# Merging the small units of two head pairs into one job, in a written order, in a causal attention kernel

### Which function is being tuned?

```python
q = jnp.einsum('hkd,bsd->bhsk', q_w, X)
k = jnp.einsum('hkd,bsd->bhsk', k_w, X)
v = jnp.einsum('hkd,bsd->bhsk', v_w, X)
scores = jnp.einsum('bhqk,bhsk->bhqs', q, k) * scale
scores = jnp.where(causal, scores, -jnp.inf)
attn = jax.nn.softmax(scores, axis=-1)
attn_out = jnp.einsum('bhqs,bhsk->bhqk', attn, v)
return jnp.einsum('hdv,bhsv->bsd', o_w, attn_out)
...
x = x + _L0_attn_ref(_layernorm(x, axis=-1), ...)
x = x + _L0_ffn_ref(_layernorm(x, axis=-1), ...)
```

### What does the change do?

An exp or max unit whose columns fit twice in a bank now takes both pairs of heads in one job: four matrix multiplications, one reduction or one exponential of twice the elements. Four exp and four max units of a group go, so 40 jobs are left. The order is a written list (M max, E exp, V value piece, + carried to the next group) in place of a computed one; the list of max units is reordered. 40 is no multiple of 3: the last job of a group takes slot 1 instead of slot 0. Group 0 of batch 0 stands ahead of the loop on TensorE and ScalarE, and the loop body is groups 1 to 3 of a batch and group 0 of the next, so that carried value pieces are carried over batch borders too. The loops of VectorE, GpSimd and the DMA issuer stay as they were.

```diff
 O_STORES = HG + 1
-MAX_COST, EXP_COST = 144, 120
-VALUE_LAG = 0.09
 SLOTS = 3
...
-        EXP_UNITS = [(k, i, s) for k in range(ST) for i in range(len(spans(k))) for s in range(HG // PAIR)]
-        PIECES = [(k, i) for k in range(ST) for i in range(len(spans(k)))]
+        def shared(width):
+            return [(0, 1)] if 2 * width <= BANK else [(0,), (1,)]
+        EXP_UNITS = [(k, i, pairs) for k in range(ST) for i, (lo, hi) in enumerate(spans(k)) for pairs in shared(hi - lo)]
         EXPS = len(EXP_UNITS)
         def exp_number(k, i, s):
-            return EXP_UNITS.index((k, i, s))
-        def off_units(t):
-            return [("off", t, s, part, lo, min(lo + BANK, t * P)) for part, lo in enumerate(range(0, t * P, BANK), 1)
-                    for s in range(HG // PAIR)]
-        def diag_units(t):
-            return [("diag", t)]
-        LATE_UNITS = diag_units(4) + diag_units(6) + off_units(7) + off_units(6) + off_units(5) + off_units(4)
-        EARLY_UNITS = off_units(2) + off_units(1) + off_units(3) + diag_units(0) + diag_units(2)
+            return [n for n, u in enumerate(EXP_UNITS) if u[:2] == (k, i) and s in u[2]][0]
+        def off(t, part, *pairs):
+            lo = (part - 1) * BANK
+            return ("off", t, pairs, part, lo, min(lo + BANK, t * P))
+        def diag(t):
+            return ("diag", t)
+        LATE_UNITS = [off(7, 1, 0), off(7, 1, 1), off(7, 2, 0), off(4, 1, 0), off(6, 1, 0), off(5, 1, 1),
+                      off(5, 1, 0), diag(4), off(5, 2, 0, 1), off(7, 2, 1), off(6, 2, 0, 1), off(4, 1, 1),
+                      off(6, 1, 1), diag(6)]
+        EARLY_UNITS = [off(3, 1, 0), off(1, 1, 0, 1), off(3, 1, 1), diag(2), diag(0), off(2, 1, 0, 1)]
         MAX_UNITS = LATE_UNITS + EARLY_UNITS
         LATE = len(LATE_UNITS)
-        TURN = LATE + 2
+        TURN = LATE + 1
+        TURN_COL = BANK - P
         UNITS = len(MAX_UNITS)
...
-            return CH if u[0] == "diag" else u[5] - u[4]
-        def timed(items):
-            whole, at, found = sum(c for c, _ in items), 0, []
-            for cost, what in items:
-                found.append((at / whole, what))
-                at += cost
+            return CH if u[0] == "diag" else len(u[2]) * (u[5] - u[4])
+        ORDER_TEXT = (
+            "M0 V5.0+ E0 M1 E1 V6.0+ M2 V7.0+ E2 M3 E3 M4 E4 V0.0 E5 M5 E6 V0.1 M6 E7 M7 E8 M8 V1.0 M9 E9 M10 "
+            "V1.1 E10 M11 V2.0 E11 M12 E12 M13 E13 M14 V2.1 E14 M15 V3.0 E15 V3.1 M16 E16 M17 E17 M18 E18 M19 "
+            "V4.0 E19 ")
+        def order_of(text):
+            found = []
+            for word in text.split():
+                if word[0] == "V":
+                    found.append(("value", tuple(int(c) for c in word[1:].rstrip("+").split(".")), word[-1] == "+"))
+                else:
+                    found.append(({"E": "exp", "M": "max"}[word[0]], int(word[1:])))
             return found
-        EXP_TIMES = timed([(PAIR * (spans(k)[i][1] - spans(k)[i][0]) + EXP_COST, ("exp", e))
-                           for e, (k, i, _) in enumerate(EXP_UNITS)])
-        MAX_TIMES = timed([(PAIR * max_cols(u) + MAX_COST, ("max", m)) for m, u in enumerate(MAX_UNITS)])
-        EXP_ENDS = [at for at, _ in EXP_TIMES[1:]] + [1.0]
-        VALUE_TIMES = [((at := EXP_ENDS[exp_number(k, i, HG // PAIR - 1)] + VALUE_LAG) % 1, ("value", (k, i), at >= 1))
-                       for k, i in PIECES]
-        FRONT_TIMES = [(1 / 8, ("front", 0)), (5 / 8, ("front", 1)), (7 / 8, ("front", 2))]
-        def in_time(*lists):
-            order = [what for _, what in sorted(sum(lists, []), key=lambda o: o[0])]
-            maxima = any(what[0] == "max" for what in order)
-            found, held = [], []
-            for what in order:
-                if what[0] == "value" and maxima and (not found or found[-1][0] != "max"):
-                    held.append(what)
-                else:
+        ORDER = order_of(ORDER_TEXT)
+        FRONTS = {EXPS // 8: 0, 5 * EXPS // 8: 1, 7 * EXPS // 8: 2}
+        def last_order():
+            found = []
+            for what in ORDER:
+                if what[0] == "exp" and what[1] in FRONTS:
+                    found.append(("front", FRONTS[what[1]]))
+                if what[0] != "max":
                     found.append(what)
-                    if what[0] == "max":
-                        found, held = found + held, []
-            return found + held
-        FULL_JOBS = [(*what, at % SLOTS) for at, what in enumerate(in_time(EXP_TIMES, MAX_TIMES))]
+            return found
+        CARRIED = [what for what in ORDER if what[0] == "value" and what[2]]
+        JOBS = len(MAX_UNITS) + EXPS
+        EVEN = JOBS // SLOTS * SLOTS
+        FULL_JOBS = [(*what, at % SLOTS if at < EVEN else (at + 1) % SLOTS)
+                     for at, what in enumerate(w for w in ORDER if w[0] != "value")]
         SHORT_JOBS = [j for j in FULL_JOBS if j[0] == "exp" or j[1] < LATE or j[1] == TURN]
         LAST_JOBS = [("exp", e, e % 2) for e in range(EXPS)]
-        assert len(FULL_JOBS) == UNITS + EXPS and len(FULL_JOBS) % SLOTS == 0
+        assert len(FULL_JOBS) == UNITS + EXPS
         TAKEN = LEAD_N + NG * UNITS - (UNITS - LATE - 1) - UNITS
...
-            def attention(b, last):
-                for g in range(G):
+            def attention(b, groups, last):
+                for g in groups:
                     n = b * G + g
...
                         a.wait_ge(pv_done, ST + n * ST + user + 1)
-                        for i, (lo, hi) in enumerate(spans(k)):
-                            for s in range(HG // PAIR):
-                                number = exp_number(k, i, s)
-                                slot = [j[2] for j in (LAST_JOBS if last and g == G - 1 else FULL_JOBS)
-                                        if j[:2] == ("exp", number)][0]
-                                a.wait_ge(scores_ready, n * EXPS + number + 1)
-                                nc.scalar.activation(probs(k, slice(PAIR * s, PAIR * (s + 1)), lo, hi),
-                                                     slot_banks(slot, hi - lo), ACT.Exp).then_inc(exp_done, 1)
-                        if k == 0 and g > 0:
-                            copy_o(n - 1, g - 1, b, 1)
+                        for number, (of, i, pairs) in enumerate(EXP_UNITS):
+                            if of != k:
+                                continue
+                            lo, hi = spans(k)[i]
+                            slot = [j[2] for j in (LAST_JOBS if last and g == G - 1 else FULL_JOBS)
+                                    if j[:2] == ("exp", number)][0]
+                            a.wait_ge(scores_ready, n * EXPS + number + 1)
+                            heads = probs(k, slice(PAIR * pairs[0], PAIR * (pairs[-1] + 1)), lo, hi)
+                            nc.scalar.activation(heads.rearrange("p (s r) n -> p r s n", r=PAIR),
+                                                 slot_banks(slot, len(pairs) * (hi - lo))
+                                                 .rearrange("p r (s n) -> p r s n", n=hi - lo), ACT.Exp) \
+                                .then_inc(exp_done, 1)
+                        if k == 0 and later(n):
+                            copy_o(n - 1, (g - 1) % G, b, 1)
                         if k == SHORT - 1:
                             copy_o(n, g, b, 0)
-                copy_o(b * G + G - 1, G - 1, b, 1)
+            attention(0, (0,), False)
             with a.Fori(0, B - 1) as b:
-                attention(b, False)
-            attention(B - 1, True)
+                attention(b, range(1, G), False)
+                attention(b + 1, (0,), False)
+            attention(B - 1, range(1, G), True)
+            copy_o(NG - 1, G - 1, B - 1, 1)
...
-                to = (2 + PAIR * slot) * BANK + P
+                to = (2 + PAIR * slot) * BANK + TURN_COL
                 pe.wait_ge(max_step, turned)
...
                 if u[0] == "off":
-                    _, t, s, _, lo, hi = u
-                    return score_pair(slot, 0, KMAX, (q_ext, t), (k_ext, lo, hi), g, s)
+                    _, t, pairs, _, lo, hi = u
+                    for at, s in enumerate(pairs):
+                        mm = score_pair(slot, at * (hi - lo), KMAX, (q_ext, t), (k_ext, lo, hi), g, s)
+                    return mm
                 for s in range(HG // PAIR):
...
                     pe.wait_ge(max_loaded[g], (b + 1) * PAIR * 16)
-                k, i, s = EXP_UNITS[number]
-                score_pair(slot, 0, KFULL, (k_ext, k), (q_ext, *spans(k)[i]), g, s).then_inc(scores_ready, 1)
+                k, i, pairs = EXP_UNITS[number]
+                lo, hi = spans(k)[i]
+                for at, s in enumerate(pairs):
+                    mm = score_pair(slot, at * (hi - lo), KFULL, (k_ext, k), (q_ext, lo, hi), g, s)
+                mm.then_inc(scores_ready, 1)
...
-            def attention(b, last):
-                for g in range(G):
+            def attention(b, groups, last):
```

(26 more changed lines are left out.)

### What did one profiled run look like?

One profiled execution on the slowest core, in us unless ns is written; L12 is line 12 of the kernel. 1 busy time (PEld: TensorE's weight loads), 2 busy tenths in 40 slices (PEclk: granted clock), 3 DMA queues, 4 the chain that ended last, 5 costly groups with the idle time before them and its releaser, 6 DMA issues.

```text
span 762.8 us, 13892 instructions
## 1 busy us (share of the span) xinstructions
PE 647.3 (85%) x4436; PEld 322.2 (42%) x4436; DVE 507.6 (67%) x832; ACT 390.6 (51%) x533; POOL 175.6 (23%) x344
## 2 busy tenths in 40 slices
PE   5758888898869888888789888887988879999998
PEld 3433433343333333343333334333333336667665
DVE  6948777774837575766467576766758127787773
ACT  2420165664635564665456465655656854435431
POOL 4465012221111112122121212222121431121110
PEclk9975599997987998999799799999999989999999
DMA  7896003030220123030203033030003201311000
GB/s 176 256 293 113 3 3 67 4 64 19 50 63 7 36 32 59 11 65 6 64 4 64 5 63 55 15 76 5 9 4 104 82 4 29 118 41 42 14 15 28
DMA packets 32518, 41.34 MB, mean 54 GB/s; under 512 B 6352, under 2 KB 21584, under 8 KB 32400
## 3 DMA queue, kind: packets, MB, share of 16 engines
q1 hardware_dynamic: 32464, 40.59, 23.3%
HBM read 25.10 MB, written 15.47 MB: 53 GB/s over the span
## 4 chain that ended last, share of the span: by engine, by line
PE 66%; DVE 15%; ACT 9%; issue 5%; DMA 2%; SPq 1%; POOL 1%; POOLq 0%; DVEq 0%; ACTq 0%
PE ps L764 26%; PE ps L801 18%; DVE max_parts L1059 10%; ACT probs_long L677 9%; PE ps L785 5%; PE ps L937 4%; PE ps L949 4%; PE ps L939 4%; DMA k_parts<-qk_split 1%; DVE xn L1011 1%; PE ps L836 1%; PE ps L931 1%; PE ps L852 1%; DVE qk_split L1018 1%; PE ps L845 0%
## 5 line engine op out<-in xcount | busy, mean ns | idle before, releaser
L1059 DVE TENSOR_REDUCE max_parts<-ps 128x2 f32<-128x1024 f32 (+4 forms) x384 | 353.6, 953 | 168.8 <-PE ps L785 94.8
L677 ACT ACTIVATE probs_long<-ps 128x1024 f32<-128x1024 f32 (+3 forms) x320 | 272.6, 874 | 203.9 <-PE ps L764 202.6
L764 PE MATMUL ps<-k_ext,q_ext 62*128 62x128 f32 (+3 forms) x1152 | 176.7, 366 | 49.8 <-ACT probs_long L677 26.0
L764 PE MATMUL ps<-q_ext,k_ext 64*128 64x512 f32 (+3 forms) x768 | 160.7, 432 | 40.5 <-DVE max_parts L1059 26.3
L581 POOL TENSOR_SCALAR_AFFINE_SELECT probs_long<-probs_long 128x256 f32<-128x256 f32 x192 | 78.1, 407 | 385.8 <-ACT probs_long L677 384.2
L801 PE MATMUL ps<-probs_long,v_ext 128*32 128x512 f32 (+3 forms) x1280 | 158.4, 579 | 0.0
L764 PEld LDWEIGHTS ps<-k_ext,q_ext 62*128 62x128 f32 x1152 | 107.7, 210 | 114.3 <-ACT probs_long L677 66.2
L764 PEld LDWEIGHTS ps<-q_ext,k_ext 64*128 64x128 f32 x768 | 72.8, 194 | 184.0 <-DVE max_parts L1059 113.3
L677 ACT ACTIVATE probs_short<-ps 128x512 f32<-128x512 f32 (+1 forms) x64 | 28.1, 489 | 47.4 <-PE ps L764 47.4
L698 ACT ACTIVATE silu<-ps 128x512 f32<-128x512 f32 x40 | 23.9, 597 | 52.5 <-PE ps L939 52.4
L801 PEld LDWEIGHTS ps<-probs_long,v_ext 128*32 128x32 f32 x1280 | 28.1, 113 | 46.1 <-issue 38.6
(11 more groups left out here) (92 smaller groups left out, 407.8 us busy)
## 6 DMA issues: line engine op xcount, KB each, us to landing
q_ext<-q_parts SPq DMA_DIRECT2D x64, 128.0 KB, 4.1
k_ext<-k_parts SPq DMA_DIRECT2D x64, 128.0 KB, 4.3
q_parts<-qk_split SPq DMA_DIRECT2D x8, 512.0 KB, 2.8
k_parts<-qk_split SPq DMA_DIRECT2D x8, 512.0 KB, 3.8
x_all<-L_attn_X SPq DMA_DIRECT2D x8, 256.0 KB, 4.3
o_dram<-o_sb SPq DMA_DIRECT2D x64, 32.0 KB
o_in<-o_dram SPq DMA_DIRECT2D x8, 256.0 KB, 3.1
linv_in<-linv_dram SPq DMA_DIRECT2D x8, 256.0 KB, 3.4
```

What stands on the lines that cost most here:

```text
L677: nc.scalar.activation(probs(k, slice(PAIR * s, PAIR * (s + 1)), lo, hi), slot_banks(slot, hi - lo), ACT.Exp).then_inc(exp_done, 1)
L764: mm = nc.tensor.matmul(ps[:, to:to + hi - lo], left_of[rows, g, s, left_at * P:(left_at + 1) * P], right_of[rows, g, s, lo:hi], start=sta ...
L1059: return nc.vector.tensor_reduce(to, scores, axis=AX.X, op=ALU.max)
```

### How fast was the old version?

| | us |
|---|---|
| time, median of 3 runs | 770.79 (769.08 to 773.94) |
| profiled execution, its own time | 764.57 |
| its span in the profile | 762.8 |
| mean granted TensorE clock | 0.917 of full |

### Did it help?

Run time went down by 12.6%.

The changed kernel took 673.11 us (672.03 to 677.55, 10 runs) beside 770.08 us (768.28 to 778.31, 10 runs) for the kernel before: ratio 0.8739, interval 0.8705 to 0.8774.

The account below looks back on a forecast made before the run. No engine was taken as full inside attention; PE was busiest, about 85 of 100, the rest small slot waits. Savings of 2.0 us a group over 15 groups, 30 us, gave 740 us, range 715 to 764.

Parts of the forecast that it names:

- The written order was counted as neutral: Order of jobs inside attention: expected no net effect, though it could hold a few us either way.
- one sixth of the waits of 4.4 us: PE's waits on slot hand-offs in attention: a sixth goes with the removed jobs, 0.7 us a group.
- One fill less for each job removed: PE in attention: each job removed saves about 0.16 us, 1.3 us a group for eight.
- The whole term for merging: PE in attention: fewer fills (1.3 us) and fewer hand-off waits (0.7 us) together save 2.0 us a group.
- VectorE's 0.6 us a group: VectorE's max reductions: merging saves 0.6 us a group, off the full path since VectorE idles a third of the time.
- Little at the borders: Batch borders: little gain expected; value pieces that are carried over merely change place.
- The stall for nothing shown: PE's idle time at batch borders, 4.5 us each, without a shown cause: remains at the loop's end, one group later.
- The strongest way to the other side: Batch borders: loops turning apart make two 4.5 us stalls of one; with halved gains 780 us; slower by over 1%: 0.07.

Follow-up runs that it names:

- E20: Not a run: an exponential job of one pair of heads in the kernel before, next to E21 in its order; the two together show as 0.51 us.
- E21: Not a run: the exponential job of one pair of heads right after E20 in the kernel before; the two together show as 0.51 us.

### Why was the prediction wrong?

The main cause of the 97 us is that merged jobs and an order written to fit them together let TensorE (PE) run almost without standing: a group (four heads of one batch) inside a batch went from 34.4 us at a granted clock of 0.90, or 31.3 us at 1.00, to 26.4 us at 1.00, with PE's standing time down from 4.4 to 0.55 us. Neither part does it alone. With the merging alone the kernel took 727.2 us (43 us less than before), with the written order alone on 48 unmerged jobs 743.8 us (27 us less), with both and the old batch borders 676.7 us (94 us less, 24 more than the two gains added up).

Over 15 of the 16 groups, from VectorE's first writing of `neg_max` to its last, the two traces differ by 90.1 us. PE stood 77.1 us of them before (511.4 less 434.3 busy) and 23.0 us after (421.4 less 398.4): 54 us. PE's busy time fell by 36 us. Of that about 20 us are clock, an estimate: the lengths of the groups times what their granted clock lacks of 1.00 add up to 42.5 us before and 22.1 us after. The other 15.5 us are 1.03 us a group (26.93 busy against 25.9, both at full clock). With the merging alone PE's busy time in a group fell by about 0.5 us (to 26.4, counting 0.3 us for two records that the trace lacks), with the order alone not at all (27.1, counting 0.5 us for three), so half of the 1.03 us came only with both.

Point by point:

- **The written order was counted as neutral.** This is the step that failed. Put on merged jobs with the old borders, it took the kernel from 727.2 to 676.7 us, 50 us, 3.35 us a group; on unmerged jobs it gave 27 us. The prediction took one sixth of the waits of 4.4 us as the part that could go, in proportion to the jobs removed. With the merging alone PE's standing time in a group fell by about 1.0 us (to 3.35, from 29.77 less 26.4 busy), near that share. But the waits aren't a fixed price for each hand-off: with the written order too they fell to 0.55 us, at the same 40 jobs. In the traces of the kernels between, several of them stand where jobs of one reader follow each other; no run isolates a single such place. With the new sequence of max units alone (places of the exponentials as before) the kernel took 709.5 us, with the new places alone 717.9 us. What is left with a half is a wait for ScalarE (new sequence, old places: 2.2 us a group) or for VectorE (new places, old sequence: 2.5 us).
- **The clock was left out.** The rows of before had it: stretches inside attention at 0.90, and after two stands of 0.70 and 0.88 us at a group's end about 6 us at half rate. It was worth 3.0 us a group in the groups that had it (34.36 against 31.32 us). With the merging alone the groups inside batches were free of it (29.75 us at 1.00), and with the written order alone too (30.27 us), except in the last batch (39.77 and 35.81 us at 0.74 and 0.81). What starts it stays open. Short stands alone don't: the full-clock groups of before have the same stands of 0.71 and 0.88 us. Nor does the cluster of four diagonal units around small exponentials: the kernel with the merging alone still has it.
- **One fill less for each job removed, 1.3 us a group:** PE's busy time fell by about 0.5 us with the merging alone and by 1.03 us with the order too, so the term was too large. It was read from a row of 0.51 us that was taken for a job of two pairs. The kernel before has no such job: the row shows two exp jobs of one pair (E20, E21) that stand side by side in its order. Such neighbours had that length already, so merging them could save nothing there. The whole term for merging, 2.0 us a group with the hand-offs, compares with 1.6 us (0.5 busy, 1.0 standing) by which merging alone shortened a full-clock group (31.32 to 29.75).
- **VectorE's 0.6 us a group, called off the path:** it was rightly counted as nothing for the time, and the busy time didn't fall either. VectorE is busy 22.68 us in a group before and 22.67 after. The means of a group's reductions add up to 22.9 us before and 22.3 after, 0.6 less as computed, so the means of single instructions don't give what leaving one out saves. The Trainium skill (Perfetto Trace Analysis, Optimizing Scalar/DVE Operations) says that part of a profiled duration, the acknowledgement of the write, overlaps with the next instruction; by that rule the busy time falls by less than the sum of the means, and the trace agrees.
- **Little at the borders:** right for the changed kernel. Without the carrying it took 676.7 us against 673.1, with overlapping intervals. On the old order with 48 jobs the carrying alone gave 756.2 us, ratio 0.9808. The stall for nothing shown stayed, one group after the border (3.6 and 3.5 us of PE, 4.5 before), and so did the slow stretch behind it: those two groups take 32.3 and 35.0 us beside 26.4.
- **The strongest way to the other side, extra stalls from loops that turn apart:** no stall of VectorE's or GpSimd's loops is seen, and the total is far away from slower. But the carrying did make one new wait, at the third border (34.0 us for the group). The last piece of a batch's output is now copied in the next group, so the row sums that VectorE must invert come later. VectorE stood 5.0 us (1.2 before) for the DMA that loads them, and PE for VectorE (the timeline of the changed kernel):

```profile
433.57 0.95 DVE L1111 RECIPROCAL l_inv<-l_in 128x128 f32<-128x128 f32 x1 [5.02 <-DMA l_in<-l_dram]
434.44 3.07 DVE L1074 TENSOR_REDUCE max_parts<-ps 128x2 f32<-128x1024 f32 x3
435.66 0.80 PE L773 MATMUL ps<-q_ext,k_ext 64*128 64x256 f32 x4 [5.54 <-DVE max_parts L1074]
```

With the old borders that group took 31.5 us, so at this border the carrying cost 2.5 us. TensorE's granted clock was 0.54 in the 5.5 us behind the stand (435.66 to 441.12 us).

What stays open: which single neighbours in the written order carry the 3.35 us, since the halves don't add, and whether an order as good exists for 48 jobs. Splitting the merged jobs in place (30.27 us a group) puts two jobs of one reader side by side, which may not be the best that 48 jobs allow.

### What carries over to other kernels?

Where engines pass work through few slots in a fixed order, and the busiest one is 85% busy, don't count the order as neutral: take the whole standing time of the busiest engine as what a new order may win (here grain and order together won 54 of 77 us), not a share of it by jobs removed. Then read the granted clock in stretches of one iteration: work at half clock may be a term of its own (here about 20 us). Change grain and order together: here each alone gave 43 and 27 us, both 94.

### What did the runs show of the hardware?

- TensorE's granted clock fell to half (0.50 from 292.42 to 298.90 us) behind two stands of 0.70 and 0.88 us that ended 2.7 us apart, where PE was otherwise busy: a value piece took 1.94 us for 1.07, and groups with that stretch took 34.4 us for 31.3. Groups at 1.00 have the same two stands (0.71 and 0.88 us), so they aren't enough for a fall.
- The Trainium skill (Perfetto Trace Analysis, Optimizing Scalar/DVE Operations) advises that breaking up instructions may help where ScalarE or VectorE is not saturated but causes bubbles on other engines. Here the measurement goes the other way: they were 57% and 66% busy in a group of 34.4 us, and grouping 48 jobs into 40 took 770.5 us to 727.2 in the old order, and 743.8 to 676.7 in the written one, which was fitted to 40.
- PE's stall for nothing shown at the turn of its loop, 3.5 to 4.5 us with a stretch at half clock behind it, came wherever the loop turned, at the batch border or a group later.
